# Reordering four engines' queues in a gated cross-attention layer: context split, spread rows, residual statistics

### What does this kernel compute?

```python
def xattn(Q, K, V, ...):                    # Q = layernorm(x), K = V = ctx
    q = split_heads(Q @ Wq + bq)            # 16 heads of 16
    k = split_heads(K @ Wk + bk)
    v = split_heads(V @ Wv + bv)
    P = softmax(einsum('bhqd,bhkd->bhqk', q, k) / sqrt(16))
    O = einsum('bhqk,bhkd->bhqd', P, v)
    return O.transpose(...).reshape(B, S, 256) @ Wo + bo
x = x + tanh(g_xattn) * xattn(layernorm(x), ctx, ctx, ...)   # x (64, 256, 256), ctx (64, 120, 256)
x = x + tanh(g_ffn) * ffn(layernorm(x), ...)
# ffn: max(x)/255 scales, rounded activations and weights, 256 -> 1024 (relu) -> 256
```

### What was edited?

GpSimd: the residual base (`xres`) comes after the reciprocal root and the first normalised tile, and the low part of the context after `o_lo`. ACT: the high part of the context is copied after the fifth exp of a step instead of after the last. SyncE: the load of x stands behind the spread rows, the context load and the spread of the low keys; the spread of the high keys stands ahead of the store. DVE: the statistics of the residual stand behind the sixth maximum (`u` = 5) instead of the first. No operation is added or removed.

```diff
--- before.py
+++ after.py
@@ -347,9 +347,6 @@
                 if exists(i, -3):
                     reciprocals_saved(i - 3, other)
                     odd_heads_moved(other, halved(r, turn, -3))
-                if exists(i, -1) and exists(i, 3):
-                    sp.wait_ge(xres_ready, i)
-                    load_x(i + 3, slot(r, 3))
                 if exists(i, -3):
                     reciprocals_spread(i - 3, other, halved(r, turn, -3))
                 if r % 2 == 0 and exists(i, 4):
@@ -357,12 +354,15 @@
                     load_ctx(i + 4)
                 if exists(i, 0):
                     keys_low_spread(i, halved(r, turn, 0), r // 2, par, par)
+                if exists(i, -1) and exists(i, 3):
+                    sp.wait_ge(xres_ready, i)
+                    load_x(i + 3, slot(r, 3))
                 if exists(i, -2):
                     denominators(i - 2, par)
+                if exists(i, 1) and r % 2 == 1:
+                    keys_high_spread(halved(r, turn, 1), ((r + 1) // 2) % 2)
                 if exists(i, -4):
                     store(i - 4, r)
-                if exists(i, 1) and r % 2 == 1:
-                    keys_high_spread(halved(r, turn, 1), ((r + 1) // 2) % 2)
                 if isinstance(i, int) and i == 2:
                     sp.wait_ge(wlo, 4)
                     sp.dma_start(w1_raw, w1.rearrange("(c p) d -> p c d", p=P)).then_inc(w1_loaded, 16)
@@ -476,17 +476,16 @@
 
             def step(i, r, turn):
                 par, other = r % 2, 1 - r % 2
-                if exists(i, -1):
-                    residual_base(i - 1, slot(r, -1), turned(r, turn, -1))
                 if exists(i, 2):
                     rstd(i + 2, par)
                     first_normalised(i + 2, par, slot(r, 2))
+                if exists(i, -1):
+                    residual_base(i - 1, slot(r, -1), turned(r, turn, -1))
                 if exists(i, -3):
                     normalised_output(i - 3, other, halved(r, turn, -3))
+                    o_low(i - 3)
                 if r % 2 == 1 and exists(i, 3):
                     context_low(halved(r, turn, 3), ((r + 3) // 2) % 2)
-                if exists(i, -3):
-                    o_low(i - 3)
 
             batches(pool, step)
 
@@ -644,14 +643,14 @@
                     if p == 3 and exists(i, 0):
                         for h in range(2):
                             queries_high_again(i, r, par, h)
+                    if p == 4 and r % 2 == 1 and exists(i, 3):
+                        context_high(halved(r, turn, 3), ((r + 3) // 2) % 2)
                     if p == 5 and exists(i, -3):
                         o_high(i - 3)
                     if p == 6 and exists(i, -1):
                         heads_kept(i - 1, other, 0, od_first)
                 if exists(i, 2) and r % 2 == 0:
                     keys_high(halved(r, turn, 2), r // 2, turn)
-                if r % 2 == 1 and exists(i, 3):
-                    context_high(halved(r, turn, 3), ((r + 3) // 2) % 2)
                 if isinstance(i, int) and i == -1:
                     act.wait_ge(tanhs, 2)
                     act.wait_ge(w_loaded[3], 16)
@@ -1086,12 +1085,12 @@
                 for u in range(UNITS):
                     if exists(i, 0):
                         maxima(i, par, u)
-                    if u == 0 and exists(i, -4):
-                        residual_statistics(i - 4, r)
                     if u in (1, 2) and exists(i, 1):
                         queries_low(i + 1, slot(r, 1), u - 1)
                     if u == 3 and exists(i, 2):
                         inputs_low(i + 2)
+                    if u == 5 and exists(i, -4):
+                        residual_statistics(i - 4, r)
                 if exists(i, -2):
                     reciprocal_sums(i - 2, par, halved(r, turn, -2))
                 if exists(i, 2) and r % 2 == 0:
```

### What did one profiled run look like?

The page is one execution under the profiler, slowest core; times in us unless marked ns, Lnnn a source line. Parts: engine busy times, 40 slices in busy tenths (PEclk is TensorE's granted clock), DMA queues, the critical chain, the costliest instruction groups (busy, mean ns, idle before and its releaser), DMA issues.

```text
span 1446.6 us, 31428 instructions
## 1 busy us (share of the span) xinstructions
PE 1254.8 (87%) x9594; PEld 940.5 (65%) x9640; DVE 1089.4 (75%) x2203; ACT 1060.3 (73%) x1742; POOL 654.4 (45%) x724
## 2 busy tenths in 40 slices
PE   3879889898898988889998899897288887999998
PEld 3667777777777777777777777775234444666665
DVE  2777777777777777777777777776289998788887
ACT  4668877788777887778877778785266664887876
POOL 6234444444444444444445444343398771333333
PEclk9899999999999999999999999998599999999999
DMA  3233333333333333333333323332243330444544
GB/s 102 58 89 97 101 92 97 95 94 100 92 95 96 91 101 92 93 101 89 102 92 94 102 84 102 96 111 69 71 133 113 102 101 1 146 157 138 169 141 151
DMA packets 155145, 146.60 MB, mean 101 GB/s; under 512 B 41952, under 2 KB 142560, under 8 KB 155104
## 3 DMA queue, kind: packets, MB, share of 16 engines
q1 hardware_dynamic: 155104, 146.08, 34.1%
HBM read 78.39 MB, written 34.60 MB: 78 GB/s over the span
## 4 chain that ended last, share of the span: by engine, by line
issue 38%; PE 24%; POOL 17%; DVE 7%; DMA 7%; SPq 3%; ACT 2%; POOLq 1%; DVEq 0%; ACTq 0%
PE psum L907 10%; PE psum L936 7%; DMA r_rows<-r_dram 6%; DVE acc_max L1134 5%; POOL o_f L469 5%; POOL xres L439 5%; POOL xn L457 2%; POOL ln_rs L449 1%; SPq L342 1%; PE psum L843 1%; PE psum L828 1%; POOL o_lo L473 1%; PE psum L801 1%; PE psum L829 1%; SPq L282 1%
## 5 line engine op out<-in xcount | busy, mean ns | idle before, releaser
L595 ACT ACTIVATE probs<-psum 120x512 f32<-120x512 f32 x512 | 296.6, 593 | 141.4 <-PE psum L829 128.9
L1023 DVE TENSOR_REDUCE m_neg<-psum 128x4 f32<-128x480 f32 x512 | 328.7, 652 | 92.3 <-PE psum L801 86.6
L828 PE MATMUL psum<-q_pair,kh_hi 128*120 128x256 f32 x1024 | 282.4, 297 | 2.3 <-ACT probs L595 1.1
L907 PE MATMUL psum<-xqT,w1q 128*128 (+1 forms) x978 | 249.1, 383 | 26.5 <-DVE acc_max L1134 18.3
L829 PE MATMUL psum<-q_max,kh_lo 80*120 80x256 f32 x1024 | 268.8, 284 | 0.0
L801 PE MATMUL psum<-kh_hi,q_pair 128*128 128x480 f32 x512 | 210.8, 412 | 52.2 <-DVE m_neg L1023 51.6
L710 ACT ACTIVATE h_i<-psum,hid_bias,hid_scale 128x512 int16<-128x512 f32 x256 | 178.4, 779 | 55.2 <-PE psum L907 45.4
L828 PEld LDWEIGHTS psum<-q_pair,kh_hi 128*120 128x120 f32 x1024 | 188.8, 184 | 43.8 <-issue 37.7
L829 PEld LDWEIGHTS psum<-q_max,kh_lo 80*120 80x120 f32 x1024 | 188.2, 184 | 9.6
L469 POOL TENSOR_TENSOR o_f<-od,r_rows 128x512 f32<-128x512 f32 x64 | 82.4, 1287 | 237.9 <-DMA r_rows<-r_dram 161.1
L907 PEld LDWEIGHTS psum<-xqT,w1q 128*128 128x128 bf16 x1024 | 92.0, 98 | 130.6 <-DVE acc_max L1134 29.0
(11 more groups left out here) (149 smaller groups left out, 2755.6 us busy)
## 6 DMA issues: line engine op xcount, KB each, us to landing
x_t<-x_dram SPq DMA_DIRECT2D x64, 512.0 KB, 4.1
x_t<-in_x SPq DMA_DIRECT2D x64, 256.0 KB, 2.7
r_rows<-r_dram SPq DMA_DIRECT2D x128, 128.0 KB
x_dram<-xres SPq DMA_DIRECT2D x64, 256.0 KB, 2.3
out<-y_t SPq DMA_DIRECT2D x32, 512.0 KB, 3.2
kh_hi<-k_hi_n SPq DMA_DIRECT2D x256, 60.0 KB, 2.2
od<-od SPq DMA_DIRECT2D x64, 128.0 KB, 2.0
ctx_t<-in_ctx SPq DMA_DIRECT2D x32, 240.0 KB, 5.4
```

Of the source, the lines that this page charges most:

```text
L595: act.activation(probs[0:KEYS, c, hl:hl + 2], bank[B_ST[p % 2]][0:KEYS].rearrange("k (e s) -> k e s", e=2), ACT.Exp, scale=SCALE).then_inc ...
L828: pe.matmul(dst, kh_hi[:, r // 2, h, j, r % 2, c], q_pair[:, r, c, h], start=True, stop=False)
L907: last = pe.matmul(bank[banks + i], w1q[:, c, f * P:(f + 1) * P], xqT[:, c, bass.ds(g * GROUP, GROUP)], start=(c == 0), stop=(c == CH - 1))
L1023: dve.tensor_reduce(m_neg[:, par, t, h:h + 4], bank[B_S[u % 2]][:, 0:HH * KEYS].rearrange("p (h k) -> p h k", h=HH), AX.X, ALU.max, negate ...
```

### How long did it take before?

| what | value |
|---|---|
| median of 3 runs | 1448.03 us (1446.02 to 1449.28) |
| the profiled execution | 1448.45 us, span 1446.6 us |
| TensorE matmul busy | 1254.8 us (87%) |
| DVE busy | 1089.4 us (75%) |
| ACT busy | 1060.3 us (73%) |
| GpSimd busy | 654.4 us (45%) |
| chain that ended last | issue 38%, TensorE 24%, GpSimd 17%, DVE 7%, DMA 7% |
| `x_t<-in_x` transfers | 64, median 2.7 us from issue to landing |

### What did the forecast say?

The prediction took TensorE to set the pace in the attention stage. Its terms, (1.4 + 1.3) x 31 pairs = 84 us, less some 8 us for new ACT stops, gave 1372 us, range 1354 to 1402.

### What happened to the run time?

The kernel now needs 6.0% less time.

| | before | changed |
|---|---|---|
| median | 1447.15 us (4 runs) | 1360.87 us (1359.13 to 1363.89, 4 runs) |
| ratio | | 0.9404, 95% interval 0.9382 to 0.9427 |
| span of the profiled execution | 1446.6 us | 1357.3 us |

The change takes 86.3 us off. All of it is in the attention stage. The first operation of DVE behind that stage starts at 1026.97 us before and at 938.3 us after, 88.7 us earlier, against 89.3 us between the two spans.

A forecast was written before the change was run, and what follows sets the result against it.

The forecast's parts named there:

- The sum: Attention stage: 1.4 us plus 1.3 us per pair of batches, times 31 pairs, claimed to remove 84 us.
- the wait on `o_lo`: TensorE's output product, once per pair of batches: its stop for `o_lo` was claimed to go, removing 1.4 us per pair.
- the wait on the maximum: TensorE's sixth score unit, once per batch: shorter wait for a row maximum, claimed some 0.65 us per batch, 1.3 per pair.
- The deduction for new stops on ACT: Attention stage: some 8 us taken off the gain for stops opening on ACT once TensorE is denser.
- SyncE's order: SyncE's queue: `o_f` some 2 us earlier in every second batch, adding no term, only keeping `o_hi` out of ACT's way.
- The other side: Load of x, issued some 5 us later, stalls DVE in every batch: 1460 us; slower by over 0.2% given 0.03.

### Why was the prediction right, and which step of it was not?

**The main cause.** The gain of 86.3 us comes from two stops of TensorE in the attention stage, where TensorE sets the pace. Once per pair of batches the output product stood 1.4 us for `o_lo`, because GpSimd did the low part of the context first and for that waited 5.0 us for ACT's last copy of the step; this stop is gone. Once per batch the sixth score unit stood 0.74 us for a row maximum, because the residual statistics stood ahead of it on DVE; this stop is down to 0.30 us. With the statistics put back behind DVE's first maximum the kernel took 1400.31 us, 39.4 more than the changed one; with the context put back on ACT and GpSimd it took 1409.06 us, 48.2 more. The two make 87.6 us, so they account for all of it. With neither of them moved, and only SyncE's order and the residual base changed, the ratio to the kernel before was 1.0001 (0.9992 to 1.0011).

**The sum.** The prediction gave 1.4 us per pair of batches for the wait on `o_lo` and 1.3 for the wait on the maximum, 84 us over 31 pairs. Measured over 19 pairs, a pair went from 30.25 to 27.28 us, 2.97 less and not 2.7. The context is worth 1.66 us of this (28.94 us per pair with it put back) and the statistics 1.31 (28.59, from 307.98 to 879.74 us for 20 pairs). So the statistics were sized right, and the context 0.26 us too low: a stop costs TensorE more than the idle time that the list of waits shows. With the context put back, the start of the matmul ahead of the stop and of the second one behind it are 1.90 us apart, without the stop 0.24, and the list has 1.40. For the statistics the list alone would have been too low as well. The listed wait fell by 0.44 us per batch, but from the turning of the inputs to the sixteen matmuls behind the sixth score unit TensorE took 512.31 - 509.20 = 3.11 us before and 509.06 - 506.59 = 2.47 after, 0.64 less; the prediction had taken the length of the operation that was moved, 0.66 us. The number of pairs was slightly high: the stage became 88.7 us shorter, which is 88.7/2.97 = 29.9 pairs, as the pipeline fills and drains at its ends. Too little per pair and one pair too many partly cancel, so that the sum came within 3 us of 86.3 is in part luck.

**The deduction for new stops on ACT** was wrong. The prediction took 8 us off for stops that would open on ACT once TensorE is denser, as the context copy in mid-batch left under 1 us of slack. No such stop opened: the changed trace has TensorE waiting only for maxima, 0.30 us per batch, and for `k_lo_n`, 0.2 us at a time. Without that deduction the sum gives 1364 us, against 1360.87 measured.

**The step that failed is SyncE's order.** The prediction said that it adds no term and only keeps `o_hi` out of ACT's way. Taken alone it indeed pays nothing. But the other two moves do not work without it. With only the statistics and the context moved the kernel took 1485.67 us, 2.7% more than before. The reason is one the prediction never looked at. The store of the residual waits for the statistics; moved from the first maximum to the sixth they start 6.38 us behind the first one and not 0.57, and with the store ahead of the spread of the high keys SyncE holds eight key transfers, 5.0 us of issuing, behind that wait. With the store alone put back SyncE stood 4.0 us there in the step with the keys, TensorE stopped 2.6 us per pair for `kh_hi`, and the kernel took 1490.91 us. The Trainium skill's page "DMA: Bandwidth & Descriptors" says in "Anatomy of one DMA — SWDGE (gpsimd) path" that a wait on a semaphore happens on the issuing sequencer, before dispatch, and not in the DMA engines. The trace of that run agrees: SyncE stood 131.4 us in 600 before the store, and the keys behind it, which ACT had written by 518.2 us, were issued only from 529.90.

**The other side.** The prediction's way to a slower kernel was a load of x that lands too late for DVE. It does not happen: the load goes out at 520.68 us, DVE reads that batch at 527.28 with no wait listed. The danger lay the other way round. With the load of x ahead of the spread rows, and the residual base late on GpSimd, SyncE waited 4.1 us for the base in every batch, ACT stood 2.9 us in every batch for the `o_f` that came late by it, and the kernel took 1480.49 us. So both halves of SyncE's new order are conditions. Whether the residual base itself had to move on GpSimd, and whether the context needs its move on both engines, was not tried.

### What carries over to other kernels?

Price a reordering by the waits of the engine that is nearly dense; here the wait for `o_lo` and the length of the operation ahead of a late maximum gave the gain to within 3 us, in part by luck. Count a stop as somewhat more than its listed idle time: 1.66 us for one listed at 1.40. Then follow every semaphore that the moved work increments: who waits for it, and what stands behind that waiter in its queue. A store is off the critical path only as long as nothing urgent is issued after it by the same engine.

### What did the runs show of the hardware?

A stop of TensorE can cost more than its length. Even at full clock the stop for `o_lo`, 1.40 us of idle time, lengthened the pair by 1.66. With the store ahead of the keys, 2.64 us of idle time behind dense matmuls were followed by 5.1 us at a granted clock of 0.66 to 0.67, a mix of 2.4 and 1.2 GHz, worth another 1.60 us at that stop; the kernel took 130 us more, where stops alone had been expected to cost 87. The stops of 1.4 us in the kernel before lowered nothing: the windows of that kernel around one of them show 1.00 throughout (from and to, length, busy time of PE, PEld, DVE, ACT and POOL, granted clock, DMA share, GB/s).

```profile
517.30:518.70 1.40, 0.02 (x1) 0.00 (x0) 0.33 (x3) 1.35 (x4) 1.40 (x3) 1.00 0.32 105
518.70:521.00 2.30, 2.27 (x18) 2.23 (x19) 0.27 (x1) 0.89 (x2) 2.22 (x4) 1.00 0.00 0
521.00:524.00 3.00, 3.00 (x31) 2.14 (x30) 2.97 (x10) 2.83 (x5) 1.41 (x3) 1.00 0.59 142
```

The Trainium skill's page "TensorE: Matmul & The Clock Gate" tells in "HAM oscillation — how this bites in real kernels" of a loop in which every pass waits for a transfer and the clock falls anew each time. The trace of the run with the store ahead of the keys agrees, with stops of 2.6 us: there are 19 in 600 us, and the mean granted clock over these 600 us is 0.93, where the changed kernel has 1.00.
